# A scatter-bound graph attention kernel: sort work cut into pieces between edge dots, node dots and picks moved between engines

## The diff under test

The fifty comparisons of chunks 1 to 4 and the mask of half of their counts are cut into pieces that VectorE runs one by one behind single edge dots of a feed. The list of stages is rearranged for it. Chunk 0 is ranked as the others are: VectorE picks 25 buckets, ScalarE the other 25, and TensorE adds 25 masked counts as well. The node dots are made by VectorE in one instruction per window, behind chunk 0's ranks, and GpSimd and ScalarE no longer take part in them. Of the first group's eight tiles each is announced to GpSimd as soon as it is scaled, where before all eight were announced together.

```diff
 PLAN = [
-    ("count", 0), ("stats",), ("scan", 0), ("rank", 0), ("nodes",), ("feed", 0, 2), ("table", 0), ("feed", 2, 6), ("self",),
-    ("count", 1), ("scan", 1), ("feed", 8, 3), ("rank", 1), ("feed", 11, 3), ("table", 1), ("feed", 14, 7),
-    ("pairs", 0, 0, 3, 21, 4), ("count", 2), ("scan", 2), ("feed", 33, 5), ("rank", 2), ("table", 2), ("feed", 38, 13),
-    ("pairs", 1, 0, 2, 51, 4), ("count", 3), ("scan", 3), ("feed", 59, 3), ("rank", 3), ("table", 3), ("pairs", 1, 2, 5, 62, 4),
-    ("count", 4), ("scan", 4), ("feed", 74, 2), ("rank", 4), ("table", 4), ("feed", 76, 3),
+    ("count", 0), ("stats",), ("scan", 0), ("rank", 0), ("nodes",), ("feed", 0, 2), ("table", 0), ("feed", 2, 3),
+    ("feed", 5, 4, "count", 1), ("self",), ("scan", 1), ("feed", 9, 3, "mask", 1), ("rank", 1), ("feed", 12, 2), ("table", 1), ("feed", 14, 7),
+    ("pairs", 0, 0, 3, 21, 4), ("feed", 33, 4, "count", 2), ("scan", 2), ("feed", 37, 3, "mask", 2), ("rank", 2), ("table", 2),
+    ("feed", 40, 11),
+    ("pairs", 1, 0, 2, 51, 4), ("feed", 59, 4, "count", 3), ("scan", 3), ("feed", 63, 2, "mask", 3), ("rank", 3), ("table", 3),
+    ("pairs", 1, 2, 4, 65, 4), ("feed", 73, 2, "count", 4), ("scan", 4), ("feed", 75, 2, "mask", 4), ("rank", 4), ("table", 4),
+    ("pairs", 1, 4, 5, 77, 2),
     ("pairs", 2, 0, 4, 79, 4), ("pairs", 2, 4, 5, 95, 3),
     ("pairs", 3, 0, 4, 98, 0), ("pairs", 4, 0, 2, 98, 0),
...
+def mask_parts(c):
+
+    for what, *at in PLAN:
+        if what == "feed" and at[2:] == ["mask", c]:
+            return GT * at[1]
+    return 1
+
+
+MASK_PARTS = [mask_parts(c) for c in range(len(CHUNKS))]
...
-            return c and BUCKETS + (c - 1) * DVE_HALF
+            return c * DVE_HALF
+
+        def masks_to(c):
+
+            return sum(MASK_PARTS[:c + 1])
...
-            pool.wait_ge(weights_copied, 4)
-            for i in range(WINDOWS // RG):
-                at = slice(RG * i, RG * i + RG)
-                pool.wait_ge(relu_done, RG * (i + 1))
-                pool.tensor_tensor(node_terms[:, at, :], acc_w[:, at, 0:FEAT],
-                                   node_w[:, :].rearrange("p (a f) -> p a f", a=1).to_broadcast([P, RG, FEAT]),
-                                   ALU.mult).then_inc(terms_done, 1)
-
             def scatter_round(r, parity):
                 for k in range(RG):
                     slot = parity * RG + k
 
-                    pool.wait_ge(fed, r * RG + k + 1)
+                    first = isinstance(r, int) and r == 0 and k == 0
+                    if not first:
+                        pool.wait_ge(fed, r * RG + k + 1)
                     if not isinstance(r, int) or r > 0:
 
                         pool.wait_ge(scattered[k], r * (16 * GT))
                     pool.sem_inc(released, 1)
                     for u in range(LAST_TILES if isinstance(r, int) and r == ROUNDS - 1 and k == RG - 1 else GT):
                         n = slot * GT + u
+                        if first and u < GT - 1:
+                            pool.wait_ge(first_rows, u + 1)
+                        elif first:
+                            pool.wait_ge(fed, 1)
...
-                for w in range(WINDOWS):
-                    act.wait_ge(terms_done, w // RG + 1)
-                    act.activation(node_terms[:, w, :], node_terms[:, w, :], ACT.Copy, accum_out=score[:, w:w + 1]).then_inc(dots_done, 1)
...
                     last = act.activation(emb, emb, ACT.Copy, scale=tags[:, u, PROB:PROB + 1])
+                    if isinstance(g, int) and g == 0 and u < GT - 1:
+                        last.then_inc(first_rows, 1)
                 last.then_inc(fed, 1)
...
-                elif what == "rank" and at[0] > 0:
+                elif what == "rank":
                     shift_chunk(at[0])
...
-            def pick_sums(i):
-                tiles = CHUNKS[0] * RT
-                for k in range(BB):
-                    pe.wait_ge(picks_done, i * BB + k + 1)
-                    pe.matmul(ranks(0, SUMS, tiles), ident[:, :], picked[:, k * tiles:(k + 1) * tiles],
-                              start=i == 0 and k == 0, stop=k == BB - 1, skip_group_check=True)\
-                      .then_inc(picks_added, 1)
-
             def half_sums(c):
                 tiles = CHUNKS[c] * RT
                 for b in range(DVE_HALF):
@@ -800,13 +808,13 @@
                     pe.wait_ge(picks_done, picks_before(c) + b + 1)
                     pe.matmul(ranks(c, SUMS, tiles), ident[:, :], picked[:, k * tiles:(k + 1) * tiles],
                               start=False, stop=False, skip_group_check=True).then_inc(picks_added, 1)
-                    pe.wait_ge(shifts_done, (c - 1) * DVE_HALF + b + 1)
+                    pe.wait_ge(shifts_done, picks_before(c) + b + 1)
                     pe.matmul(ranks(c, SUMS, tiles), ident[:, :], picked[:, a * tiles:(a + 1) * tiles],
                               start=False, stop=b == DVE_HALF - 1, skip_group_check=True).then_inc(shifts_added, 1)
 
             def count_sums(c):
                 tiles = CHUNKS[c] * RT
-                pe.wait_ge(counted_done, c)
+                pe.wait_ge(counted_done, masks_to(c))
                 pe.wait_ge(picks_done, picks_before(c) + 1)
                 for b in range(DVE_HALF, BUCKETS):
...
                     first_tiles(at[0])
-                    if at[0] == 0:
-                        for i in range(BUCKETS // BB):
-                            pick_sums(i)
-                    else:
-                        count_sums(at[0])
-                        half_sums(at[0])
+                    count_sums(at[0])
+                    half_sums(at[0])
...
-            def count_chunk(c):
+            def count_bucket(c, b):
 
                 t0, tiles = FIRST[c] * RT, CHUNKS[c] * RT
-
-                for b in range(BUCKETS):
-                    dve.tensor_scalar(hot[:, b * tiles:(b + 1) * tiles], bucket[:, t0:t0 + tiles], float(b), None,
-                                      ALU.is_equal).then_inc(hots_done, 1)
-                dve.wait_ge(hots_done, (c + 1) * BUCKETS)
+                dve.tensor_scalar(hot[:, b * tiles:(b + 1) * tiles], bucket[:, t0:t0 + tiles], float(b), None,
+                                  ALU.is_equal).then_inc(hots_done, 1)
 
             def scan_chunk(c):
 
                 tiles = CHUNKS[c] * RT
                 flat = BUCKETS * tiles
+                dve.wait_ge(hots_done, (c + 1) * BUCKETS)
                 none = bank(CONSTS, ZERO, 1).to_broadcast([P, flat]) if c > 0 else hot[:, 0:flat]
                 done(dve.tensor_tensor_scan(count[:, 0:flat], hot[:, 0:flat], none, 0.0, ALU.add, ALU.max))
                 by_bucket = count[:, 0:flat].rearrange("p (b t) -> p b t", t=tiles)
                 if c == 0:
                     dve.wait_ge(pool_set, 16)
                 dve.tensor_copy(ends[:, 1:BUCKETS + 1], by_bucket[:, :, tiles - 1]).then_inc(ends_done, 1)
-                if c > 0:
-
-                    dve.wait_ge(ends_done, c + 1)
-                    half = slice(DVE_HALF * tiles, flat)
-                    dve.tensor_tensor(count[:, half], count[:, half], hot[:, half], ALU.mult).then_inc(counted_done, 1)
+                dve.wait_ge(ends_done, c + 1)
+                if c == 0:
+                    mask_counts(0, 0)
+
+            def mask_counts(c, part):
+
+                tiles = CHUNKS[c] * RT
+                lo, n = DVE_HALF * tiles, (BUCKETS - DVE_HALF) * tiles
+                at = slice(lo + n * part // MASK_PARTS[c], lo + n * (part + 1) // MASK_PARTS[c])
+                dve.tensor_tensor(count[:, at], count[:, at], hot[:, at], ALU.mult).then_inc(counted_done, 1)
...
-                count_of, bufs = (BUCKETS, BB) if c == 0 else (DVE_HALF, DVE_BUFS)
-                for b in range(count_of):
-                    n, k, at = picks_before(c) + b, b % bufs, slice(b * tiles, (b + 1) * tiles)
-                    if b >= bufs:
-
-                        dve.wait_ge(picks_added, n - bufs + 1)
+                for b in range(DVE_HALF):
+                    n, k, at = picks_before(c) + b, b % DVE_BUFS, slice(b * tiles, (b + 1) * tiles)
+                    if b >= DVE_BUFS:
+
+                        dve.wait_ge(picks_added, n - DVE_BUFS + 1)
                     dve.scalar_tensor_tensor(out=picked[:, k * tiles:(k + 1) * tiles], in0=count[:, at],
                                              scalar=shift[:, b:b + 1], in1=hot[:, at],
                                              op0=ALU.add, op1=ALU.mult).then_inc(picks_done, 1)
                 dve.wait_ge(picks_added, picks_before(c + 1))
-                if c > 0:
-                    dve.wait_ge(shifts_added, c * DVE_HALF)
+                dve.wait_ge(shifts_added, picks_before(c + 1))
...
+                dve.wait_ge(weights_copied, 4)
+                dve.wait_ge(relu_done, WINDOWS)
+                for w in range(WINDOWS):
+                    dve.scalar_tensor_tensor(out=node_terms[:, w, :], in0=acc[:, w * ROW:w * ROW + FEAT], scalar=1.0,
```

(43 more changed lines are left out.)

## The computation

```python
# x [6250,128], src [100000] node of each edge, edge_attr [100000,128]
edge_index = jnp.stack([src, dst])
h = jnp.maximum(_layernorm(x, axis=-1), 0.0)
x = x + _L0_gnn_ref(h, edge_index, edge_attr_128, L0_gnn_a, L0_gnn_a_2)

# inside _L0_gnn_ref, with x = h
edge_h = jnp.concatenate([x[src], edge_embed], axis=1)
edge_m = jnp.einsum('ef,of->eo', edge_h, a)
powers = -jax.nn.leaky_relu(edge_m @ a_2[0], negative_slope=ALPHA)
edge_e = jnp.exp(powers)
e_rowsum = jax.ops.segment_sum(edge_e, src, num_segments=n_nodes)
e_rowsum = jnp.where(e_rowsum == 0.0, 1e-12, e_rowsum)
h_prime = jax.ops.segment_sum(edge_e[:, None] * edge_m, src, num_segments=n_nodes)
return h_prime / e_rowsum[:, None]
```

## Baseline

| | |
|---|---|
| median of 3 runs | 1154.72 us (1150.04 to 1158.63) |
| span of the profiled execution | 1155.5 us |
| VectorE busy | 834.4 us, 72% |
| GpSimd busy | 806.9 us, 70% |
| ScalarE busy | 622.5 us, 54% |
| TensorE matmul busy | 611.8 us, 53% |
| GpSimd scatters | 782, 767.5 us busy |
| GpSimd in the chain that ended last | 19% of the span |

### Its profile

The page is one execution under the profiler, slowest core; times in us unless marked ns, Lnnn a source line. Parts: engine busy times, 40 slices in busy tenths (PEclk is TensorE's granted clock), DMA queues, the critical chain, the costliest instruction groups (busy, mean ns, idle before and its releaser), DMA issues. The chain is left out here.

```text
span 1155.5 us, 21963 instructions
## 1 busy us (share of the span) xinstructions
PE 611.8 (53%) x5524; PEld 539.6 (47%) x5525; DVE 834.4 (72%) x3065; ACT 622.5 (54%) x2067; POOL 806.9 (70%) x826
## 2 busy tenths in 40 slices
PE   1144446246762163111655168762767562979997
PEld 0143436235551153111544167652656452778886
DVE  7986976888689957543557969768486543957787
ACT  3926435547562344423545257962376652888775
POOL 2727776777778777777777777777777777777402
PEclk9975758557786576555768578885578786989999
DMA  9999994999873744749887478974797769679744
GB/s 285 359 337 369 384 335 140 317 348 324 303 235 102 251 127 132 261 136 340 262 283 251 131 268 264 314 242 130 234 353 260 239 209 298 193 270 295 250 148 112
DMA packets 203971, 291.55 MB, mean 252 GB/s; under 512 B 19368, under 2 KB 144519, under 8 KB 203751
## 3 DMA queue, kind: packets, MB, share of 16 engines
q1 hardware_dynamic: 160852, 167.63, 45.4%
q10 hardware_dynamic: 18002, 69.95, 17.6%
q0 software_dynamic: 25024, 52.90, 12.9%
HBM read 158.94 MB, written 131.47 MB: 251 GB/s over the span
## 5 line engine op out<-in xcount | busy, mean ns | idle before, releaser
L563 POOL DMA_INDIRECT ordered_rows<-feed,dest x782 | 767.5, 982 | 267.3 <-issue 241.3
L885 PE MATMUL psum<-back,hots 128*128 128x129 f32 x2128 | 335.6, 316 | 36.1 <-DVE hots L1212 25.3
L885 PEld LDWEIGHTS psum<-back,hots 128*128 128x128 f32 x2128 | 300.0, 222 | 76.3 <-issue 74.9
L717 ACT ACTIVATE apart<-lanes,back 128x128 bf16<-128x128 bf16 x504 | 161.3, 389 | 184.9 <-PE psum L885 154.9
L660 ACT ACTIVATE feed<-feed 128x128 f32<-128x128 f32 (+1 forms) x784 | 238.7, 387 | 0.2 <-issue 0.2
L850 PE MATMUL psum<-score_parts,place_hot 128*128 128x50 bf16 x2352 | 99.6, 204 | 244.5 <-DVE place_hot L1116 224.9
L850 PEld LDWEIGHTS psum<-score_parts,place_hot 128*128 128x128 bf16 x2352 | 90.8, 110 | 255.5 <-DVE place_hot L1116 233.8
L1116 DVE TENSOR_SCALAR place_hot<-place_rows,lane 128x1024 bf16<-128x1024 bf16 (+1 forms) x98 | 52.0, 530 | 171.2 <-SPq L412 169.4
L1125 DVE SCALAR_TENSOR_TENSOR junk<-feed,psum 128x128 bf16<-128x128 f32 x784 | 169.8, 279 | 0.0
L652 ACT ACTIVATE feed<-leaky 128x8 f32<-128x8 f32 (+2 forms) x98 | 20.4, 208 | 245.0 <-DVE leaky L1148 245.0
L1212 DVE TENSOR_TENSOR hots<-psum,back 128x512 f32<-128x512 f32 (+1 forms) x133 | 94.4, 710 | 4.0 <-DMA back<-ordered_rows 4.0
(11 more groups left out here) (161 smaller groups left out, 734.1 us busy)
## 6 DMA issues: line engine op xcount, KB each, us to landing
ordered_rows<-empty SPq DMA_DIRECT2D x19, 3696.0 KB, 18.2
back<-ordered_rows ACTq DMA_DIRECT2D x123, 528.0 KB
feed<-in_edge_attr SPq DMA_DIRECT2D x97, 512.0 KB, 6.2
place_rows<-places SPq DMA_DIRECT2D x98, 256.0 KB, 5.8
ordered_rows<-feed,dest POOLq DMA_INDIRECT x782
back<-ordered_rows SPq DMA_DIRECT2D x10, 528.0 KB
self_part<-acc ACTq DMA_DIRECT2D x1, 3234.0 KB, 15.0
acc<-in_x SPq DMA_DIRECT2D x4, 768.0 KB, 8.5
```

The lines of the kernel that those rows point to most:

```text
L563: pool.indirect_dma_start(out=ordered, out_offset=bass.IndirectOffsetOnAxis(ap=dest[:, n:n + 1], axis=0), in_=feed[:, n * ROW:(n + 1) * RO ...
L717: act.activation(apart[:, v * P:(v + 1) * P], lanes[:, :], ACT.Abs, bias=tags[:, u, PLACE:PLACE + 1], scale=-1.0).then_inc(apart_done, 1)
L885: last = pe.matmul(psum[:, bass.ds(outs[u], FEAT + 1)], hots[:, hot_buffer(k) * GT + u, :], back[:, n:n + FEAT + 1], start=False, stop=u = ...
```

## Timing with the edit

Faster: a run takes 0.76% less time than it did.

The changed kernel takes 1144.49 us (median of 6 runs, 1143.19 to 1146.80), beside 1154.0 us for the kernel before (6 runs). The ratio is 0.9924, 95% interval 0.9905 to 0.9943: 0.8% faster, about 9 us, where 20 us were forecast. The profiled execution has a span of 1145.0 us, 10.5 us less than before.

What follows compares the result with a forecast made beforehand. The prediction took GpSimd's 782 scatters to bound the kernel. From 1154.7 us it took off 14 (held scatters), 4 (dry spot) and 2 (start), giving 1135 us, range 1127 to 1146; faster by over 1%: 0.83.

Steps and rivals of the forecast that it cites:

- What bounds the kernel: GpSimd's 782 scatters, about 1.26 us each, set the time; the 70 us after them hang on the last scatter.
- Held scatters: GpSimd scatters slowed to 3 to 6 us beside VectorE's bulk operations; cutting these into pieces gains 14 of 17.5 us.
- The dry spot: GpSimd ran dry for 4.2 us at 194 us; feeding twelve groups before chunk 1's ranking gains 4 us.
- The start: Everything before the first scatter: gains and costs nearly cancel, net 2 us earlier.
- Relief of VectorE's small instructions beside GpSimd's products: Before the first scatter: GpSimd's node terms go, and 2 us taken by tiny VectorE operations beside them; about 9 us back.
- The mask: Before the first scatter, chunk 0's added mask costs 1.5 us.
- the dots: Before the first scatter, 49 node dots on VectorE add about 10 us behind the ranks.
- Half of the picks on ScalarE: Before the first scatter, halving VectorE's picks saves 2 us, less than 7 of 14.1, as TensorE was as busy adding.
- The single announcement: Before the first scatter, announcing the first group's rows singly gives back about 2 us.
- the forecast's first paragraph: The rule that a microsecond gained in the scatters, or before the first, is a microsecond of the kernel.
- The strongest way to the other side: VectorE's longer queue runs GpSimd dry before chunks 1 to 4, 6 us each, stalls stay: 1165 us; slower by over 1%: 0.03.

## Looking back

### Why the prediction was wrong

The forecast was 20 us gained, 1135 us; 9.5 us came, 1144.5 us. That lies inside its range of 1127 to 1146 us, near the slow end, but it is less than the 1% to which it gave a chance of 0.83. The gain comes from single scatters that VectorE no longer holds up. What failed is that the forecast also counted a wait of GpSimd as removed, and counted savings on both sides of it.

**What bounds the kernel: right.** The forecast took the 782 scatters on GpSimd for the limit, 1.26 us each. In every kernel tried the time followed the last scatter, with a tail of 68.9 to 71.4 us.

**Held scatters: right, in cause and size.** It took 14 us of a 17.5 us excess for scatters held up by blocks of comparisons and masks. They lost 14.2 us before (3.0, 2.3, 5.05, 2.3 and 1.5 us) and nothing after. This is where the gain comes from: with the comparisons and masks of chunks 2 to 4 put back into blocks, and nothing else, the ratio to the kernel before went from 0.9924 back to 0.9967, and with only the masks back to 0.9963. In the kernel before, VectorE's comparisons, scan and mask of chunk 1 stand so, with the first scatters beside them on GpSimd:

```profile
117.33 6.72 DVE L976 TENSOR_SCALAR sorting<-bucket 128x224 bf16<-128x224 bf16 x50
124.08 23.49 DVE L985 TENSOR_TENSOR_SCAN sorting<-sorting,psum 128x11200 bf16<-128x11200 bf16 x1
...
147.85 3.08 DVE L994 TENSOR_TENSOR sorting<-sorting 128x5600 bf16<-128x5600 bf16 x1
```

```profile
117.67 0.96 POOL L563 DMA_INDIRECT ordered_rows<-feed,dest  x1 [0.30 <-issue]
118.94 0.98 POOL L563 DMA_INDIRECT ordered_rows<-feed,dest  x1 [0.31 <-issue]
120.22 3.96 POOL L563 DMA_INDIRECT ordered_rows<-feed,dest  x1 [0.30 <-issue]
```

The fifty comparisons end at 124.05 us and the third of these scatters at 124.18 us; the two before it, inside the same row of comparisons, passed. A held scatter ends just behind the row. The Trainium skill, page "SBUF — State Buffer", section "A bandwidth-pool intuition that's wrong (but worth ruling out)", has a DMA issued by GpSimd beside a tensor_copy on VectorE blocked until VectorE's end and some 115 ns more; the 0.13 us here agree, for the one that was held. Why the two others passed, no row here shows.

**The dry spot: this step failed.** The forecast read that GpSimd had run dry for 4.2 us before chunk 1's rows were ready and said that one more group fed in front (8 scatters, 10.1 us of work) would remove it: 4 us gained. It grew to 6.3 us. Two terms were left out. First, the new order made the rows later: the first scatter of the group behind the ranks went from 198.23 to 205.14 us, 6.9 us. The scan of chunk 1 began 4.1 us later, behind one group more:

```profile
128.14 23.49 DVE L987 TENSOR_TENSOR_SCAN sorting<-sorting,psum 128x11200 bf16<-128x11200 bf16 x1
```

From its end to the ranks VectorE took 18.0 us instead of 14.8 us, as the mask in 24 pieces is busy for 6.8 us and in one block for 3.1 us; the ranks and the feed behind them took 0.3 us less. Second, GpSimd came to the spot sooner for the very gain that had been counted elsewhere: two of the held scatters (5.3 us) stood in front of it. The sum closes: 4.2 + 6.9 - 10.1 + 5.3 = 6.3 us. So the stalls and the dry spot were added as if independent, where the first 5.3 us saved only lengthened the wait behind them. What counts up to 205 us is when those rows are ready, less what was fed before them: the 97th scatter began only about 3.2 us earlier than before (205.14 us, against 198.23 us plus 8 scatters of 1.26 us). Behind it 8.9 us of held scatters fell away, 12.1 us in all; the last scatter came 12.0 us earlier. With 13 groups fed before the ranks instead of 12 the dry spot vanished and the ratio went to 0.9889, and to 0.9887 when timed again; their intervals overlap that of the changed kernel.

**The start: this step failed too.** The forecast was 2 us earlier (its own terms add up to 1.5 us); the first scatter moved from 76.8 to 77.0 us, and in seven other executions with the same start it came at 77.1 to 78.4 us. Its parts:
- Relief of VectorE's small instructions beside GpSimd's products: right. The scan of 50 elements took 2.08 us before and 0.26 us after, and the picks began at 44.3 instead of 52.9 us. These 8.7 us are net of the mask, so 10.3 us came back where 9 us were forecast.
- The mask took 1.6 us and the dots 10.5 us, as forecast. From the end of the picks' sums to the first scatter it took 17.6 us, against 6.5 us in the kernel before with single announcements, so the dots and what hangs on them cost 11.1 us.
- Half of the picks on ScalarE: the forecast was 2 us gained, and this is the term of the start that failed. TensorE's additions set the pace, all fifty were still made, and 25 sums of counts came on top: 15.2 us instead of 14.7 us. With all picks on VectorE again and no mask the first scatter came at 74.6 us, against 77.1 us, so dividing them, mask included, cost some 2.5 us.
- The single announcement brings 2.7 us to the first scatter, measured from the end of TensorE's additions, where 2 us were forecast. In the kernel before, alone, it changed the time by nothing (ratio 1.0001, 0.9977 to 1.0025): chunk 1's rows were ready no earlier (the first scatter behind the dry spot at 199.18 us, against 198.23 us), so a longer stall in front and a longer dry spot took it.

The sum: -10.3 + 1.6 + 0.5 (picks) + 11.1 - 2.7 = 0.2 us.

The error of rule here is the forecast's first paragraph, that a microsecond before the first scatter is a microsecond of the kernel. It holds only with no dry spot behind it. With the node dots moved in between the picks, where VectorE waits for TensorE, the first scatter came 5.7 us earlier and the last only 2.1 us; chunk 1's rows came 4.2 us earlier as well, so the start is shared in part, not free.

**The tail: not forecast, not explained.** From the last scatter to the end it took 71.4 us instead of 69.9 us in the profiled executions. Of the 16 profiled executions of all kernels, 14 lie between 68.9 and 70.6 us and two, this one among them, at 71.4 us, so this may be mere variation. One step of TensorE took 3.69 us in the changed kernel at 1081.69 us, where steps there take some 2.2 us; no run isolates it.

In sum the forecast was -14 (held) - 4 (dry) - 2 (start) = -20 us. The profiles give -14.2 + 2.1 + 0.2 + 1.5 = -10.4 us against 10.5 us between the two spans, and the medians 9.5 us.

The strongest way to the other side had VectorE's longer queue run GpSimd dry before all of chunks 1 to 4, 6 us each, with the stalls kept: 1165 us, which its own terms do not give (four times 6 us instead of the 4.2 us, and 2 us off for the start, make some 1172 us). It did lengthen the queue, at chunk 1 alone; behind it the ring of fed groups was deep enough, and no later wait was longer than usual.

### What to carry to other kernels

When one engine sets the time, look for the places where it ran dry, and don't add savings from either side of one: what is saved in front of it only lengthens the wait, unless it makes the awaited data ready sooner as well, and a stall in front of it is free up to the wait's length. Only the saving behind it counts as it stands. To move such a place, work out when the awaited data become ready, with all that the change puts in front of them, and how much work stands ready till then. Dividing a loop between two engines gained nothing here, since a third one adds up its parts and already ran without a gap; filling the waits of the loop with other work (here the node dots) gave 5.7 us at that place, of which 2.1 us reached the last scatter.

### What the runs showed of the hardware

- A mask (tensor_tensor on bf16, both inputs in SBUF) holds up a scatter issued by GpSimd. Every scatter that began during a mask in one block ended 0.83 us after the mask's end, in the kernel before (148.48 + 3.28 us against 147.85 + 3.08 us) and in the kernel with only masks in blocks (424.44 against 423.61 us). The Trainium skill, page "SBUF — State Buffer", section "Who interferes with whom", infers that such an instruction does not keep descriptors from being made; where it and these measurements differ, the measurements decide.
- A row of fifty comparisons (tensor_scalar on bf16) held at most one scatter, which ended 0.13 us after the row, and others in the same row passed. In the kernels with rows in blocks each of the six rows of comparisons of 128x224 held one. The three of 128x168 and the three of 128x56 held none, though the former are as long; this one, of the kernel before, had scatters of 0.95 to 0.96 us throughout:

```profile
628.26 6.40 DVE L976 TENSOR_SCALAR sorting<-bucket 128x168 bf16<-128x168 bf16 x50
```

  No run says why.
- Cutting such an instruction does not help by itself. Twenty-four pieces of some 0.2 us in a row held a scatter for 2.5 us beyond its usual time, at chunk 2, another for 2.3 us at chunk 3 and none at chunk 4; the pieces with an edge dot between them (which reads one of its inputs from PSUM) held none.
- A scan of 23.5 us on VectorE, right behind the comparisons and as long as 18 scatters, held up none of them. One of its inputs is in PSUM; what of it lets the scatters pass was not tried.
